# Deformable convolution and a mixture of experts in one kernel: the closing steps of the offset phase in four PSUM banks, the first group's samples worked on beside them, and loop heads placed on an instruction page

**Profiler page.** How to read it: one execution, slowest core, us unless ns; L and a number is a source line. 1 busy time by engine, 2 the same in 40 slices (tenths; PEclk the granted TensorE clock), 3 DMA queues, 4 the chain that set the end, 5 groups by cost and what they waited for, 6 DMA issues and landing times.

```text
span 3117.1 us, 73604 instructions
## 1 busy us (share of the span) xinstructions
PE 3006.4 (96%) x22880; PEld 2798.6 (90%) x22880; DVE 2775.7 (89%) x7881; ACT 2097.4 (67%) x3882; POOL 1544.4 (50%) x1166
## 2 busy tenths in 40 slices
PE   6995899999999999999999999999999999999998
PEld 6995799999999999999999999999999999999997
DVE  5786999999999999999999999999999999999984
ACT  6663667666776766766776766676667676667664
POOL 0003655555555555555555556555555555555540
PEclk9997899999999999999999999999999999999999
DMA  8886866777767677777777677777777767767740
GB/s 253 240 234 212 299 227 227 231 238 230 231 232 230 225 235 226 227 231 237 230 231 232 229 233 230 225 229 231 238 231 231 228 230 232 233 222 229 237 162 14
DMA packets 247924, 702.90 MB, mean 225 GB/s; under 512 B 41387, under 2 KB 74947, under 8 KB 247499
## 3 DMA queue, kind: packets, MB, share of 16 engines
q0 software_dynamic: 165888, 604.05, 59.6%
q1 hardware_dynamic: 81995, 98.33, 10.5%
HBM read 647.41 MB, written 54.87 MB: 225 GB/s over the span
## 4 chain that ended last, share of the span: by engine, by line
PE 75%; DVE 12%; issue 6%; SPq 3%; ACT 2%; DMA 2%; DVEq 0%; ACTq 0%
PE ps L958 22%; PE ps L973 20%; PE ps L989 18%; PE ps L930 9%; DVE samp L696 5%; DVE moe L725 3%; PE ps L1030 2%; SPq L264 2%; DMA sets<-xc 1%; DVE sT_lo L702 1%; DVE h_lo L714 1%; PE ps L1042 1%; PE ps L883 1%; PE ps L943 1%; ACT moe L453 1%
## 5 line engine op out<-in xcount | busy, mean ns | idle before, releaser
L355 POOL DMA_INDIRECT work<-table,set_a x576 | 734.9, 1276 | 902.3 <-DVE samp L696 547.6
L355 POOL DMA_INDIRECT work<-table,set_b x576 | 807.1, 1401 | 566.9 <-DVE samp L696 440.0
L958 PE MATMUL ps<-cw,sT_hi 128*128 128x256 f32 x4608 | 871.5, 286 | 0.0
L537 ACT ACTIVATE sT_hi<-ps 128x512 fp32r<-128x512 f32 x576 | 343.8, 597 | 751.3 <-PE ps L930 751.2
L958 PEld LDWEIGHTS ps<-cw,sT_hi 128*128 128x128 f32 x4608 | 742.3, 190 | 40.4 <-DVE sT_lo L702 1.8
L973 PE MATMUL ps<-tnT_hi,big 128*128 128x512 f32 x2048 | 768.6, 416 | 1.8 <-ACT moe L500 1.8
L989 PE MATMUL ps<-big,h_hi 128*128 128x256 f32 x4096 | 746.5, 280 | 6.0 <-DVE moe L725 5.9
L696 DVE SCALAR_TENSOR_TENSOR samp<-work,set_a,samp 128x256 f32<-128x256 f32 x1728 | 718.8, 478 | 13.9 <-ACT samp L441 10.6
L696 DVE SCALAR_TENSOR_TENSOR samp<-work,set_b,samp 128x256 f32<-128x256 f32 x1728 | 719.0, 479 | 3.1 <-ACT samp L441 1.6
L958 PE MATMUL ps<-cw,sT_lo 128*128 128x256 f32 x2304 | 653.5, 284 | 0.0
L989 PEld LDWEIGHTS ps<-big,h_hi 128*128 128x128 f32 x4096 | 634.0, 188 | 13.1 <-issue 5.4
(11 more groups left out here) (115 smaller groups left out, 3317.8 us busy)
## 6 DMA issues: line engine op xcount, KB each, us to landing
table<-work SPq DMA_DIRECT2D x128, 256.0 KB, 4.3
work<-in_x SPq DMA_DIRECT2D x32, 512.0 KB, 4.9
xc<-in_x SPq DMA_DIRECT2D x32, 512.0 KB, 4.4
out<-moe SPq DMA_DIRECT2D x64, 256.0 KB, 2.8
work<-table,set_a POOLq DMA_INDIRECT x576, 5.2
work<-table,set_b POOLq DMA_INDIRECT x576, 5.7
moe<-in_w SPq DMA_DIRECT2D x2, 2048.0 KB, 8.8
sets<-xc SPq DMA_DIRECT2D x32, 90.0 KB, 4.1
```

The costliest lines, as they stand in the source:

```text
L355: pool.indirect_dma_start(out=work[:, n % SLOTS, :], out_offset=None, in_=table_flat, in_offset=bass.IndirectOffsetOnAxis(ap=set_sb[n // H ...
L537: act.activation(sT_hi[:, m % 2, :, :, :].rearrange("p q k n -> p (q k n)"), bank(m % 2), ACT.Copy).then_inc(s_shi, 1)
L958: ins = pe.matmul(ps[:, 2 + j // 2, (j % 2) * C:(j % 2 + 1) * C], h[:, m % 2, q, k, :], cw[:, t, k, part * C:(part + 1) * C], start=False, ...
```

**Starting point.**

| | before |
|---|---|
| time, median of 3 runs | 3117.02 us (3114.91 to 3119.06) |
| the profiled execution's own time | 3118.87 us |
| its span in the profile | 3117.1 us |
| mean granted clock of PE | 0.990 |
| PE / DVE / ACT / POOL busy | 96% / 89% / 67% / 50% |

**Computes.**

```
# x: (4, 256, 64, 64).  _ln_c: layer norm over channels, _ln_t: over a token's 256 values
x = x + deform_conv(_ln_c(x), weight (256,256,3,3), bias, offset_w (18,256,3,3), offset_b)
t = tokens(x)                                    # (4, 4096, 256)
t = t + moe(_ln_t(t), router_w, w1, b1, w2, b2)  # 8 experts of 256x256, top 2, gelu, softmax weights
return from_tokens(t)

def deform_conv(x, ...):
    offset = conv3x3(x, offset_w) + offset_b     # 18 = 9 taps x (y, x) for each output pixel
    p_y, p_x = base + offset                     # a fractional position for each tap
    y0, x0 = floor(p_y), floor(p_x)
    sampled = 0
    for dy, dx in ((0, 0), (0, 1), (1, 0), (1, 1)):
        valid = corner (y0+dy, x0+dx) lies in the image
        w = (weight in y) * (weight in x)
        sampled += x[:, y0+dy, x0+dx] * (w * valid)
    return einsum('bckhw,ock->bohw', sampled, weight) + bias

def moe(tokens, ...):
    probs = softmax(tokens @ router_w.T); the top 2, weights normalized -> combine
    out = tokens
    for e in range(8):
        out = out + combine[:, e] * (gelu(tokens @ w1[e] + b1[e]) @ w2[e] + b2[e])
    return out
```

**Change tried.**

- `coords` and PE's shift take bank 7, 6, 3 or 4 for the last four groups. PE therefore does its closing steps without a wait for DVE's use of each but one, and its wait for all sets before phase B goes.
- DVE does the closing steps 32 and 33, then starts the first group's samples, and does the last four `coords` behind pairs 1, 1, 2 and 3 of that group. ACT multiplies the first corners of pairs 0 and 1 between its closing steps.
- For this the first set and the first x tile are loaded at step 7 (before: at step 32 and after the last set), the scratch of `coords` moves from `xc` to `moe` and `small`, x and token buffers move to other slots of `work`, and the first group's gathers go out slot by slot as those come free.
- Splitting the experts' weights (one instruction of ACT and one of DVE for each of w1 and w2) moves: w1's from the passage to pairs 1 (ACT) and 3 (DVE) of the first group, w2's from pairs 4 and 5 to 7 and 9.
- In the first group PE and ACT make the low part of all 18 pairs.
- All loops are opened with a helper that places the loop's head at slot 0 of an instruction page of its engine.

```diff
+A_OPEN = G + 2
+O_LATE, LATE_BANKS = G - 4, (7, 6, 3, 4)
+M_COORDS = (1, 1, 2, 3)
+M_HIGH, M_LOW = (1, 7), (3, 9)
...
-        xin = [work[:, q:q + 1, :].rearrange("p s (k n) -> p (s k) n", k=CC) for q in (0, 1)]
+        xin = [work[:, q:q + 1, :].rearrange("p s (k n) -> p (s k) n", k=CC) for q in (3, 4)]
...
-        xtok, xnorm = [tok4(2), tok4(3)], [tok4(4), tok4(5)]
-        offs_sb = work[0:OM, 8, 0:ROWS * PX].rearrange("p (r x) -> p r x", r=ROWS)
+        xtok, xnorm = [tok4(5), tok4(6)], [tok4(7), tok4(8)]
...
+        def turned(e, first, end):
+            return nc.Fori(first, end, engines=(e.engine,), head_slot={e.engine: 0})
...
+        def pe_makes_low(i, m):
+            return (isinstance(i, int) and i == 0) or m in LOW_PE
...
+        def shifted(o):
+            late = isinstance(o, int) and o >= O_LATE
+            return ps[:, LATE_BANKS[o - O_LATE] if late else 6, 0:72]
...
 SP
             for i in range(A_PEEL):
+                if i == A_LAG + 1:
+                    sp.wait_ge(s_set, 16)
+                    load_set(0, 0)
+                    load_set(0, 1)
+                    load_again(0)
                 phase_a(i, i % 2)
...
-            with sp.Fori(A_PEEL // 2, G // 2 - 1) as two:
+            with turned(sp, A_PEEL // 2, G // 2 - 1) as two:
...
                 phase_a(i, i % 2, False)
-                if i == G:
-                    sp.wait_ge(s_set, 16 * (G - A_LAG + 1))
-                    load_set(0, 0)
-                    load_set(0, 1)
-                if i == G + A_LAG - 2:
-                    sp.wait_ge(s_ehi, 1)
-                    sp.wait_ge(s_elo, 1)
-                    sp.dma_start(stage_e, w2).then_inc(s_stage, 16)
-
-            sp.wait_ge(s_set, 16 * G)
-            load_again(0)
+
+            sp.wait_ge(s_ehi, 1)
+            sp.wait_ge(s_elo, 1)
+            sp.dma_start(stage_e, w2).then_inc(s_stage, 16)
...
 POOL
-            for q in range(2):
-                pool.wait_ge(s_tab[q], 16 * 4 * (G // 2))
-            pool.wait_ge(a_t2, G)
+            pool.wait_ge(a_xn, GPI + 4)
...
-                    if first and n == SLOTS - 1:
-                        pool.wait_ge(a_ot, G)
+                    if first and n == 3:
+                        pool.wait_ge(a_t1, G)
+                    if first and n == 5:
+                        pool.wait_ge(a_xn, G)
+                    if first and n == 7:
+                        pool.wait_ge(a_t2, G)
+                        for q in range(2):
+                            pool.wait_ge(s_tab[q], 16 * 4 * (G // 2))
...
 ACT, phase_b
-                    if first and m == 4:
-                        experts_high(1)
+                    if first and m in M_HIGH:
+                        experts_high(M_HIGH.index(m))
...
             act.wait_ge(s_cb, 16 * CC)
+            phase_a(G, G % 2)
+            first_corner(0, 0, True)
+            phase_a(G + 1, (G + 1) % 2)
+            first_corner(0, 1, True)
             x_and_bias(0)
-            first_corner(0, 0, True)
+            for i in range(G + 2, G + O_LAG):
+                phase_a(i, i % 2)
             phase_b(0, True, False, False, True, True)
...
 DVE
-            for i in range(G, A_STEPS):
-                if i == G + A_LAG - 1:
-                    experts_low(0)
...
+            for i in range(G, A_OPEN):
                 phase_a(i, i % 2)
...
+                    for n, at in enumerate(M_COORDS):
+                        if first and m == at:
+                            phase_a(A_OPEN + n, n % 2)
+                    if first and m in M_LOW:
+                        experts_low(M_LOW.index(m))
...
 PE, phase_a
-                    if not isinstance(i, int) or o >= 1:
+                    if not isinstance(i, int) or 1 <= o <= O_LATE + 1 and o != O_LATE:
                         wait_apart(pe, a_pos, o)
...
-                            ins = pe.matmul(ps[at:at + WW, 6, j * OC:(j + 1) * OC], offs_sb[:, r, tx:tx + WW],
+                            ins = pe.matmul(shifted(o)[at:at + WW, j * OC:(j + 1) * OC], offs_sb[:, r, tx:tx + WW],
...
-            pe.wait_ge(a_set, G)
             pe.wait_ge(s_cwlo, 5)
-            pe.wait_ge(s_b2, 1)
             pe.wait_ge(s_ident, 1)
...
-                    if samp_ and m in LOW_PE:
+                    if samp_ and pe_makes_low(i, m):
                         low_pair(i, m)
```

More of the change, by code:

```diff
@@ L53, in build @@
     table_flat = table.rearrange("b y x h (c o) -> (b y x h c) o", o=1)
+    table_first = table[0:1, :, :, :, :].rearrange("b y x h (c o) -> (b y x h c) o", o=1)
     sets = nc.dram_tensor("sets", (G, 2, P, WI), f32, kind="Internal").ap()
@@ L87, in build @@
         moe = sb("moe", [P, 5, 1024])
+        offs_sb = moe[0:OM, 0, 0:ROWS * PX].rearrange("p (r x) -> p r x", r=ROWS)
         x1 = moe[:, 0:1, :].rearrange("p s (j c) -> p (s j) c", j=TILES)
@@ L124, in build @@
         comb24 = cst[:, 0:TILES * 3 * NE].rearrange("p (j e) -> p j e", j=TILES)
[L126 to L130, removed]
+        pos, flr, gt, clp, w_hi1, w_lo0 = [moe[:, 0, 528 + 72 * n:528 + 72 * (n + 1)] for n in range(6)]
+        set_out, t36 = sm(48, 2 * WI).rearrange("p (s n) -> p s n", s=2), sm(48 + 2 * WI, 36)
+        flr_i = sm(84 + 2 * WI, 72).bitcast(i32)
         samp_flat = samp[:, :, :, :].rearrange("p a q c -> p (a q c)")
@@ L173, in wait_apart, with low_count @@
                 e.sem_inc(s_apart[e.engine], 1)
+        def pe_makes_low(i, m):
+            return (isinstance(i, int) and i == 0) or m in LOW_PE
+        def low_count(i, m, of):
+            if isinstance(i, int) and i == 0:
+                return m + 1
+            return (PAIRS if of is LOW_PE else 0) + len(of) * (i - 1) + of.index(m) + 1
         def wait_low(e, i, m):
@@ L178, in wait_low @@
                 i, m = i - 1, m + PAIRS
-            of, s = (LOW_PE, s_slp) if m in LOW_PE else (LOW_DVE, s_slo)
-            e.wait_ge(s, len(of) * i + of.index(m) + 1)
+            by_pe = pe_makes_low(i, m)
+            e.wait_ge(s_slp if by_pe else s_slo, low_count(i, m, LOW_PE if by_pe else LOW_DVE))
         class Chain:
@@ L269, in phase_a @@
                                  set_out).then_inc(s_set, 16)
[L271 to L276, removed]
-            with sp.Fori(A_PEEL // 2, G // 2 - 1) as two:
-                for q in range(2):
-                    phase_a(2 * two + q, q)
             def load_set(i, h):
@@ L286, in load_again @@
                 sp.dma_start(xc[:, :, :], src.rearrange("a p k n -> (a p) k n")).then_inc(s_xc, 16)
+            for i in range(A_PEEL):
+                if i == A_LAG + 1:
[4 more added lines that the diff above has]
+                phase_a(i, i % 2)
+            sp.wait_ge(s_cwhi, 5)
+            sp.wait_ge(s_cwlo, 5)
+            sp.dma_start(stage_e, w1).then_inc(s_stage, 16)
+            with turned(sp, A_PEEL // 2, G // 2 - 1) as two:
+                for q in range(2):
+                    phase_a(2 * two + q, q)
             def store(i, c):
@@ L322, in _ @@
             phase_b(1, True, True, False, True)
-            with sp.Fori(2, G - 1) as i:
+            with turned(sp, 2, G - 1) as i:
                 phase_b(i, True, True, True, True)
@@ L355, in gathers @@
                     pool.indirect_dma_start(
-                        out=work[:, n % SLOTS, :], out_offset=None, in_=table_flat,
+                        out=work[:, n % SLOTS, :], out_offset=None, in_=table_first if first else table_flat,
                         in_offset=bass.IndirectOffsetOnAxis(
@@ L361, in _ @@
             gathers(0, True)
-            with pool.Fori(1, G) as i:
+            with turned(pool, 1, G) as i:
                 gathers(i, False)
@@ L402, in phase_a @@
                     act.wait_ge(a_oc, o + 1)
+                    if isinstance(i, int) and o == 0:
+                        act.wait_ge(s_cwlo, 3)
                     if not isinstance(i, int) or o >= 1:
@@ L418, in _ @@
                 phase_a(i, i % 2)
-            with act.Fori(A_PEEL // 2, G // 2) as two:
+            with turned(act, A_PEEL // 2, G // 2) as two:
                 for q in range(2):
                     phase_a(2 * two + q, q)
-            for i in range(G, G + O_LAG):
-                phase_a(i, i % 2)
             def experts_high(n):
@@ L427, in experts_high @@
                 act.activation((w1h, w2h)[n].rearrange("p e k n -> p (e k n)"), stage_e, ACT.Copy).then_inc(s_ehi, 1)
-            experts_high(0)
-            act.activation(b2_hi, b2_sb, ACT.Copy).then_inc(s_b2hi, 1)
             def first_corner(i, m, first):
@@ L456, in samples_low @@
             def samples_low(i, m):
-                act.wait_ge(s_neg, len(LOW_PE) * i + LOW_PE.index(m) + 1)
+                act.wait_ge(s_neg, low_count(i, m, LOW_PE))
                 act.activation(sT_lo[:, m % 2, :, :, :].rearrange("p q k n -> p (q k n)"),
@@ L516, in phase_b @@
                     if samp_:
-                        if m + 1 < PAIRS:
+                        if first and m == 0:
```

(47 more changed lines are left out.)

**Forecast.** DVE's work was taken to set the pace until the second group's samples at 348.50, with PE busy nearly throughout behind that. 19 us gained there plus 5 us from the loop heads made 24 us, or 3093 us, between 3079 and 3105.

**Outcome.** Change in run time: +0.29%.

| | before | after |
|---|---|---|
| time, median of 8 runs | 3116.57 us (3114.16 to 3119.06) | 3126.27 us (3121.23 to 3128.31) |
| ratio to before, 95% interval | | 1.0029 [1.0019, 1.0040] |
| the profiled execution's own time, its span | 3118.87 us, 3117.1 us | 3125.86 us, 3124.1 us |
| PE / DVE / ACT / POOL busy | 96 / 89 / 67 / 50% | 97 / 89 / 67 / 50% |

The change made the kernel slower, by 0.29%. The page after: PE's busy share and its granted clock in 40 slices.

What follows compares the result with a forecast made beforehand.

Steps and rivals of the forecast that it cites:

- 19 us of the gain: Passage and first group: DVE's work would end at 329 against 348.50, so 19 us gained.
- Placed loop heads remove most of 5.3 us of issue waits and as much again in phase B, 5 us at the end: Loops of both phases: placed heads remove most of phase A's 5.3 us, as much in B; some 5 us reach the end.
- The one way to be slower that was named: Phase B's 30 turns: about 1 us longer each on PE, 30 lost against 19 gained, about 3128; slower by over 0.2%: 0.06.
- The gathers and loads that now start early are free: Phase A: not stated; the forecast's sum names only the 19 us and the loop heads' 5 us.
- PE ends its closing steps at about 265.9, as before, so that pair 2 starts at about 269: Passage: PE finishes closing steps at about 265.9; with about 3 us for transposes and first corners, DVE takes pair 2 at 269.
- From pair 2 the first group is 57 us of DVE's work and 3 of waiting: First group: 16 pairs 39.5 us, coordinates 7.3, splits 8.8, small steps 1.5, 57 in all; some 3 us waiting, ending at 329.
- What the first group gains reaches the end: After the first group: PE is busy nearly throughout, so the group's gain, 19 us, should reach the end.

**Why the prediction was wrong.**

The prediction was 3093 us, 24 us faster; the kernel took 3126.27, slower by 0.29%. 19 us of the gain were to come from the passage between the phases, where PE stood still for 24.64 us before, and 5 from the placed loop heads. The passage did give something back. What the prediction left out was what the change costs outside the passage.

**The main cause: the preparations for the earlier start, and the way into the placed loops, cost more than the passage returned.** In the profiled execution phase A ended 10.4 us later than before (by the start of ACT's last copy of x), the passage and first group gave 6.2 back (by the start of PE's router multiplication of group 0), and the entry of phase B's loop cost 3.4 more (by that of group 1). Of the 10.4 us, opening phase A's loops plainly took back 3.4, and holding the early gathers to the end of phase A took back 4.9. With these two and group 28's coordinates ahead of the samples, and all else of the change kept, 0.6 was left of the 10.4, and the kernel took 3110.39 us, 0.17% [0.08, 0.26] faster than before. These three points are thus what turned a small gain into a loss, with a reserve: with them PE's 2.91 us at phase B's loop went too, though its head stayed placed, and 4.7 of the 14.7 us between the profiled spans lie there.

The steps of the prediction:

1. *Placed loop heads remove most of 5.3 us of issue waits and as much again in phase B, 5 us at the end.* Failed, in sign. The turns got hardly cheaper: in phase A's loop that wait went from 5.3 to 3.9 us, and from the second group to the last the changed kernel gained 0.6 us on the one before in 30 turns. The entry got dear. SyncE branched into its loop just behind the 2 MB load of the first expert weights and stood for 6.63 us, and for 4.55 at its loop of phase B, where no such load runs; PE stood 2.91 us at its loop of phase B. The heads placed in the old kernel, and nothing else, made it 0.21% slower [0.12, 0.30]; phase A's loops opened plainly in the new one took it from 0.29% above the old kernel to 0.06%. Over half of that (4.8 of 8.7 us in the profiled executions) lies at phase B's loop, where PE no longer stood.
2. *The one way to be slower that was named: placed heads lengthen each of the 30 turns by about 1 us, which gives about 3128.* Wrong mechanism; that its time lies near the measured one is luck. The turns were not longer, and the placing is what keeps them short: with all heads plain the changed kernel took 3258.92 us, with 126 instruction packets between 600 and 2900 us where otherwise there are none. The heads cure what the changed code would bring with it and the kernel before did not have; the prediction saw neither side.
3. *The gathers and loads that now start early are free.* Not said, but assumed: the sum has no term for phase A. Three gathers in the middle of phase A delayed the store of a set, DVE waited 5.26 us for it, and one step of the pipeline (from ACT's copy 14 of x to copy 15) took 12.2 us where before it took 7.1. Moved to the end of phase A they no longer did that, but DVE's wait for another set's store there grew from 4.49 to 7.72 us, read in the slowest execution: the time fell from 0.29% to 0.16% above the old kernel.
4. *PE ends its closing steps at about 265.9, as before, so that pair 2 starts at about 269.* Failed: PE went on to the samples at 283.3, and pair 2 started at 285.45. Of the 16.5 us at pair 2, 10.4 came from phase A. Another 5.0 were a wait that the prediction could have read in the diff: PE still waits for DVE's use of group 28's offsets before it shifts group 29, and DVE now does that behind two pairs of samples (4.83 us). The wait is stricter than the banks ask for: group 29's shift writes bank 6, which group 27 was the last to use; a wait for group 27 alone was not run. Then PE's matmuls ran on a slower clock: it fell while PE stood, and from 274.3 to 278.1 us the granted clock was 0.50, the level of 1.2 GHz, and the offset convolution took 4.87 us; in an earlier closing step, at 1.00, the level of 2.4 GHz, it had taken 3.14. With the coordinates put first PE's wait fell to 2.01 us and the kernel to 3120.78 us, 0.09% [0.00, 0.18] above the old one.
5. *From pair 2 the first group is 57 us of DVE's work and 3 of waiting.* Measured 66.2 us (285.45 to 351.66). DVE's work was sized about right; it waited 9.75 us for ACT's first corners behind pair 2, the longest wait 3.66. Taking the subtractions off DVE (0.69 us a pair) moved them to PE and ACT, and ACT also has one split of expert weights in the middle. Given back to DVE, 10.35 us of subtractions lengthened the group by only 3.8. The term was mis-sized by about 6 us.
6. *What the first group gains reaches the end.* Right of what stood behind it: PE's router multiplication started 7.6 us late for group 1 and 7.0 us late for the last group.

The sum of the profiled execution: forecast -24; against it 10.4 (phase A), 6 (PE's wait and the slow clock, 285.45 less 269 less 10.4), 6 (the first group), 4.4 (from DVE's start on the second group, 3.2 us late, to the router of group 1, 7.6 late; the entry of phase B's loop lies in between), and 4.4 of the loops' 5 us that did not come: +7, as measured (3124.1 less 3117.1 in the spans).

What stays open: why PE stops at the placed loop of phase B in some programs (2.91 us in the changed kernel) and not in others (none with phase A's loops plain, in the old kernel with placed heads, or with the subtractions back on DVE), whether the 2 MB load lengthens SyncE's stop, and where the slower executions of the old kernel with placed heads lose their time. The early loads of the set and of x were not moved by themselves.

**What to carry to other kernels.**

Work that is started early is not free because the engine that issues it is idle: ask which stores and loads it will run beside, and which engine waits for those. When two engines exchange places, follow each wait that remains between them, above all one left in on an otherwise loosened chain. Code placement has two prices, one at the entry and one at each turn. Read both in the very program that you mean to keep: here an edit elsewhere in the code took a stop of 2.91 us away from a loop whose head stayed as it was.

**What the runs showed of the hardware that was not expected.**

- A taken branch to a loop's placed head cost SyncE 6.63 us (6.84 in the old kernel with placed heads) beside a 2 MB load, 4.55 us at phase B's loop with no such load, and 0.48 us there in the kernel with phase A's loops plain. That the load makes the stop longer is thus not shown. The Trainium skill ("Runtime: NRT & Kernel Launch", "Instruction fetch mechanics") calls this a fetch stall after a branch out of the pages at hand; that it can reach 6.63 us is this case's measurement.
- The same loops, with the code ahead of them changed and no placing, went from no instruction packets to 126 between 600 and 2900 us, and from about 87 us a group to about 92.
- Three gathers of 0.5 MB each held up a store of 90 KB, so that DVE stood 5.26 us in the middle of phase A; with them held to its end that wait was gone, and with seven gathers there another was 7.72 us, against 4.49 with four.
